# Host-turned attention weights, a reordered prologue, and the split of the second expert's weights moved in the first expert step

**Profiler page.** One profiled execution on the slowest core, in us unless ns is written; L12 is line 12 of the kernel. 1 busy time (PEld: TensorE's weight loads), 2 busy tenths in 40 slices (PEclk: granted clock), 3 DMA queues, 4 the chain that ended last, 5 costly groups with the idle time before them and its releaser, 6 DMA issues.

```text
span 2184.4 us, 50685 instructions
## 1 busy us (share of the span) xinstructions
PE 2070.1 (95%) x17484; PEld 1853.8 (85%) x17484; DVE 1635.9 (75%) x3337; ACT 1284.3 (59%) x2168; POOL 954.0 (44%) x916
## 2 busy tenths in 40 slices
PE   4799999999999998499999999999999999999998
PEld 3577777777776776399999999999999999999998
DVE  6688888888888886377777777777777777777775
ACT  1356566656556555266666666666666666666664
POOL 4134333333333342255555544455555545445552
PEclk9799999999999999699999999999999999999999
DMA  2457665666655563112411411413214133132110
GB/s 75 125 134 129 134 132 130 128 128 134 133 129 134 122 134 118 73 30 32 139 29 33 144 29 25 140 29 93 81 31 143 31 83 85 29 82 82 29 21 3
DMA packets 151103, 192.11 MB, mean 88 GB/s; under 512 B 35528, under 2 KB 132558, under 8 KB 149008
## 3 DMA queue, kind: packets, MB, share of 16 engines
q1 hardware_dynamic: 107296, 110.23, 22.5%
q0 software_dynamic: 43760, 81.27, 14.9%
HBM read 306.40 MB, written 60.85 MB: 168 GB/s over the span
## 4 chain that ended last, share of the span: by engine, by line
PE 86%; DVE 5%; ACT 3%; issue 3%; DMA 1%; SPq 1%; POOL 1%; DVEq 0%; ACTq 0%; POOLq 0%
PE bank L1406 21%; PE bank L1408 21%; PE bank L1407 21%; PE bank L1474 5%; PE bank L1413 5%; PE bank L1462 3%; PE bank L1445 3%; DVE mx L1017 2%; PE bank L1401 2%; PE bank L1585 1%; PE bank L1511 1%; ACT probs L770 1%; PE bank L1484 1%; DVE xT_lo L1001 1%; DMA kst<-parts_rows 1%
## 5 line engine op out<-in xcount | busy, mean ns | idle before, releaser
L1406 PE MATMUL bank<-xeT_hi,w_lo 128*128 128x256 f32 x2272 | 644.0, 283 | 6.4 <-DVE hid L1272 4.9
L1408 PE MATMUL bank<-xeT_hi,w_hi 128*128 128x256 f32 x2272 | 643.5, 283 | 0.0
L1407 PE MATMUL bank<-xeT_lo,w_hi 128*128 128x256 f32 x2272 | 643.0, 283 | 0.0
L1257 DVE TENSOR_TENSOR w_lo<-w_raw,w_hi 128x1024 fp32r<-128x1024 f32 x426 | 514.1, 1221 | 161.9 <-ACT w_hi L822 152.1
L822 ACT ACTIVATE w_hi<-w_raw 128x1024 fp32r<-128x1024 f32 x426 | 439.9, 1050 | 9.3 <-DMA w_raw<-in_L_ffn_W,weight_now 9.3
L1406 PEld LDWEIGHTS bank<-xeT_hi,w_lo 128*128 128x128 f32 x2272 | 433.8, 191 | 7.0 <-DVE hid L1272 5.1
L1407 PEld LDWEIGHTS bank<-xeT_lo,w_hi 128*128 128x128 f32 x2272 | 433.7, 191 | 0.0
L1408 PEld LDWEIGHTS bank<-xeT_hi,w_hi 128*128 128x128 f32 x2272 | 433.6, 191 | 0.0
L770 ACT ACTIVATE probs<-bank 128x512 f32<-128x512 f32 x512 | 297.3, 605 | 217.5 <-PE bank L1462 217.3
L1017 DVE TENSOR_REDUCE mx<-bank 128x2 f32<-128x512 f32 x512 | 342.9, 688 | 64.8 <-PE bank L1445 51.6
L1406 PE MATMUL bank<-w_hi,hid_lo 128*128 128x256 f32 x1136 | 326.9, 288 | 0.0
(11 more groups left out here) (187 smaller groups left out, 3528.3 us busy)
## 6 DMA issues: line engine op xcount, KB each, us to landing
kst<-parts_rows SPq DMA_DIRECT2D x384, 64.0 KB, 2.7
parts_rows<-qparts SPq DMA_DIRECT2D x32, 384.0 KB, 3.3
parts_rows<-kparts SPq DMA_DIRECT2D x32, 384.0 KB, 2.7
qst<-parts_rows SPq DMA_DIRECT2D x64, 192.0 KB, 3.0
x_tok<-in_x SPq DMA_DIRECT2D x32, 256.0 KB, 5.6
out_x<-x_tok SPq DMA_DIRECT2D x32, 256.0 KB, 6.5
qst<-parts_rows SPq DMA_DIRECT2D x64, 128.0 KB, 3.2
y_rows<-y_tok SPq DMA_DIRECT2D x32, 256.0 KB, 2.2
```

The costliest lines, as they stand in the source:

```text
L1257: dve.tensor_tensor(piece(w_lo[b], n), piece(w_raw[b], n), piece(w_hi[b], n), ALU.subtract)\
L1406: pe.matmul(dst, st_lo, mv_hi, start=start, stop=False)
L1407: pe.matmul(dst, st_hi, mv_lo, start=False, stop=False)
L1408: return pe.matmul(dst, st_hi, mv_hi, start=False, stop=stop)
```

**Starting point.**

| what | before |
|---|---|
| median of 3 executions | 2186.35 us (2185.01 to 2187.11) |
| the profiled execution: time, span | 2186.27 us, 2184.4 us |
| mean granted TensorE clock | 0.981 |
| TensorE busy | 2070.1 us, 95% |
| VectorE, ScalarE, GpSimd busy | 75%, 59%, 44% |
| TensorE on the chain that ended last | 86% |

**Task.**

```python
def attention(x, q_weight, k_weight, v_weight, w_weight, u_weight, styles, num_heads):   # 16 heads of 16
    def _dcoef(weight, style):
        return jax.lax.rsqrt(jnp.einsum('oi,bi->bo', jnp.square(weight), jnp.square(style)) + EPS_DM)
    s1 = styles[:, :H]
    s2 = styles[:, H:]
    x = x * s1[:, None, :]
    mu = jnp.mean(x, axis=-1, keepdims=True)
    var = jnp.mean(jnp.square(x - mu), axis=-1, keepdims=True)
    x = (x - mu) * jax.lax.rsqrt(var + EPS_IN)
    ...
    q = heads(jnp.einsum('bsh,oh->bso', x, q_weight) * q_dc[:, None, :])
    k = heads(jnp.einsum('bsh,oh->bso', x, k_weight) * k_dc[:, None, :])
    v_flat = jnp.einsum('bsh,oh->bso', x, v_weight) * v_dc[:, None, :] * s2[:, None, :]
    attn = jax.nn.softmax(jnp.einsum('bhqd,bhkd->bhqk', q, k) * scale, axis=-1)
    out = jnp.einsum('bhqk,bhkd->bhqd', attn, v)...
    out = jnp.einsum('bsh,oh->bso', out, w_weight) * w_dc[:, None, :]
    return out + jnp.einsum('bsh,oh->bso', v_flat, u_weight) * u_dc[:, None, :]

def experts(x, Wr, W1, W3, W2):              # 8192 tokens, 8 experts, top 2, 2560 places each
    logits = jnp.clip(xf @ Wr, -CLAMP, CLAMP)
    top_v, top_i = jax.lax.top_k(logits, K)
    ...
    h = jax.nn.silu(jnp.einsum('ecd,edf->ecf', xe, W1)) * jnp.einsum('ecd,edf->ecf', xe, W3)
    ye = jnp.einsum('ecf,efd->ecd', h, W2)
    ...
    out = jnp.zeros((T, D), x.dtype).at[tokens].add(wk[:, None] * yp)

x = x + experts(attention(x, ...), Wr, W1, W3, W2)   # x is (32, 256, 256), cond (32, 512)
```

**Modification.** The host hands over the five attention weights already turned (and q's and k's in the order that the stacks want), in one tensor, and the conditions turned. The transposes on TensorE, and their evictions by VectorE, go. Each weight has its own semaphore, the squares of the last two are made by ScalarE, the sums of squares stand in one bank and are read once. Sample 0 is normalised ahead of the coefficients; the two memsets of `qst` move from GpSimd to VectorE, behind that; the projections of sample 1 are placed among the scores of sample 0. In the last slots only four of the first expert's six pieces are split, the other two (VectorE's part) behind the plan. In the first expert step the six pieces of the next weights are split behind all gates.

```diff
@@ -110,7 +110,7 @@
     return count.value if count.i is None else eng.compute_val(count.value)
 
 
-def adaln_moe(nc, x, cond, wq, wk, wv, ww, wu, wr, w_rows, out):
+def adaln_moe(nc, x, cond, w_in_T, cond_T, wr, w_rows, out):
...
@@ -233,12 +233,10 @@
         slot_i = sb_attention("slot_i", [P, C, TOPK], U32)
         entry = sb_attention("entry", [P, C, TOPK, 2], I32)
 
...
         empty = o_rows[:, 0:2 * TABLE_ROWS // P].bitcast(I32).rearrange("p (n w) -> p n w", w=2)
-        cond_sb = o_rows[0:B, 2 * S:2 * S + 2 * D]
-        assert 2 * TABLE_ROWS // P <= 2 * S
         dsum = y_tok[:, :, :].rearrange("p c d -> p (c d)")[:, 0:5 * C * B].rearrange("p (n c b) -> p n c b", n=5, c=C)
...
@@ -413,17 +412,18 @@
 
         @block.sync
         def _(sp):
-            for n, w in enumerate(weights):
-                sp.dma_start(wload[n][:, :, :], w.rearrange("(c p) i -> p c i", p=P)).then_inc(w_in, 16)
-            sp.dma_start(cond_sb[:, :], cond).then_inc(small_in, 16)
-            sp.dma_start(wr_sb[:, :, :], wr.rearrange("(c p) e -> p c e", p=P)).then_inc(small_in, 16)
+            sp.dma_start(condT[:, :, :].rearrange("p n b -> p (n b)"), cond_T).then_inc(cond_in, 16)
+
+            def load_weight(n):
+                sp.dma_start(wT[n][:, :, :].rearrange("p c o -> p (c o)"), w_in_T[n]).then_inc(w_in[n], 16)
 
             def load_x(t, p):
 
                 met = ahead(sp, t - 1)
-                sp.wait_ge(const_ready, CONSTANTS)
-                sp.wait_ge(xs_ready, met)
-                sp.wait_ge(out_is_x, ((t - 1) * 16).value)
+                if not (t.i is None and t.first < 2):
+                    sp.wait_ge(const_ready, CONSTANTS)
+                    sp.wait_ge(xs_ready, met)
+                    sp.wait_ge(out_is_x, ((t - 1) * 16).value)
                 sp.dma_start(x_tok[p][:, :, :], x[bass.ds(t.value, 1), :, :].rearrange("b (c p) d -> p (b c) d", p=P))\
                     .then_inc(x_in[p], 16)
                 sp.dma_start(s1_all[p][:, :], cond[bass.ds(t.value, 1), 0:D].to_broadcast([P, D])).then_inc(x_in[p], 16)
...
@@ -480,8 +480,12 @@
                     .then_inc(out_is_x, 16)
 
             def pro():
+                load_weight(WQ)
                 load_x(Count(0), 0)
+                for n in (WK, WV, WW, WU):
+                    load_weight(n)
                 load_x(Count(1), 1)
+                sp.dma_start(wr_sb[:, :, :], wr.rearrange("(c p) e -> p c e", p=P)).then_inc(wr_in, 16)
                 copy_x(Count(0), 0)
                 copy_x(Count(1), 1)
...
@@ -550,14 +554,11 @@
             for p in (0, 1):
                 pool.memset(vaug[p][:, :, :, HD:HD + 1], 1.0).then_inc(const_ready, 1)
             pool.wait_ge(const_ready, CONSTANTS)
-            for p in (0, 1):
-                pool.memset(qst[p][KS:P, :, :], 0.0).then_inc(rows_ready, 1)
-            pool.wait_ge(rows_ready, 2)
             pool.dma_start(slots.rearrange("(p n) w -> p (n w)", p=P), empty[:, :, :].rearrange("p n w -> p (n w)"))\
                 .then_inc(table_empty, 16)
 
-            pool.wait_ge(table_empty, 16)
-            for n in range(3):
+            def weight_low(n):
+
                 pool.wait_ge(wT_hi_ready, n + 1)
                 pool.tensor_tensor(wT_lo[n][:, :, :], wT[n][:, :, :], wT_hi[n][:, :, :], ALU.subtract)\
                     .then_inc(wT_lo_ready, 1)
@@ -600,9 +601,14 @@
                             .then_inc(entries_out, 16)
 
             def pro():
-                for t, p in ((Count(0), 0), (Count(1), 1)):
-                    scale_x(t, p)
-                    inverse_root(t)
+                scale_x(Count(0), 0)
+                weight_low(WQ)
+                inverse_root(Count(0))
+                weight_low(WK)
+                weight_low(WV)
+                scale_x(Count(1), 1)
+                inverse_root(Count(1))
+                pool.wait_ge(table_empty, 16)
                 for t, p in ((Count(0), 0), (Count(1), 1)):
                     split(t, p)
...
@@ -723,11 +729,13 @@
         @block.scalar
         def _(act):
             for n in range(3):
-                act.wait_ge(set_drained, n + 2)
+                act.wait_ge(w_in[n], 16)
                 act.activation(wT_hi[n][:, :, :], wT[n][:, :, :], ACT.Copy).then_inc(wT_hi_ready, 1)
-            act.wait_ge(set_drained, 11)
+            for n in (WW, WU):
+                act.wait_ge(w_in[n], 16)
+                act.activation(squares[n][:, :, :], wT[n][:, :, :], ACT.Square).then_inc(sq_act, 1)
+            act.wait_ge(set_drained, 1)
             act.activation(dcoef_all[:, :, :, :], dsum[:, :, :, :], ACT.Sqrt).then_inc(roots_ready, 1)
-            act.wait_ge(d_ready, 3)
 
             def ev_xT(t, p):
...
@@ -802,6 +810,8 @@
             def pro():
                 for t, p in ((Count(0), 0), (Count(1), 1)):
                     ev_xT(t, p)
+                    if p == 0:
+                        act.wait_ge(d_ready, 3)
                     parts_free(t, 0)
                     first_part(t, p, "q", WQ, qparts, q1_ready)
...
@@ -884,8 +894,9 @@
 
                 def step(s, j):
                     more = exists(s, 1)
+                    early = 0 if s.i is None and s.first == 0 else PAIRS
                     for f in range(PAIRS):
-                        if more:
+                        if more and f < early:
                             split_high(s + 1, j + 1, f)
                         gate(s, f)
                         if f >= 1:
@@ -893,7 +904,7 @@
                     hidden_high(s, PAIRS - 1)
                     if more:
                         take_high(s + 1, j + 1)
-                        for n in range(PAIRS, PIECES):
+                        for n in range(early, PIECES):
                             split_high(s + 1, j + 1, n)
                     weigh_out(s, j)
 
@@ -907,6 +918,11 @@
 
             for p in (0, 1):
                 dve.memset(kst[p][KS:P, :, :], 0.0).then_inc(rows_zero, 1)
+            dve.wait_ge(cond_in, 16)
+            dve.tensor_tensor(condsq[:, :, :], condT[:, :, :], condT[:, :, :], ALU.mult).then_inc(sq_ready, 1)
+            for n in range(3):
+                dve.wait_ge(w_in[n], 16)
+                dve.tensor_tensor(squares[n][:, :, :], wT[n][:, :, :], wT[n][:, :, :], ALU.mult).then_inc(sq_ready, 1)
             dve.wait_ge(const_ready, CONSTANTS)
...
             dve.memset(base[:, 0, :], 0.0).then_inc(base_step, 1)
-            dve.wait_ge(numbers_ready, 5)
-            dve.tensor_scalar(expert_base[:, :], expert_no[:, :], float(CAP), None, ALU.mult).then_inc(d_ready, 1)
-            dve.wait_ge(set_filled, 1)
...
-                .then_inc(set_drained, 1)
-            dve.wait_ge(set_drained, 1)
-            dve.tensor_tensor(condsq[:, :, :], condT[:, :, :], condT[:, :, :], ALU.mult).then_inc(sq_ready, 1)
-            for n in range(5):
-                dve.wait_ge(set_filled, n + 2)
-                src = banks[2 + (n + 1) % 2][:, :].rearrange("p (c o) -> p c o", c=C)
-                for c in range(C):
-                    if n in (WQ, WK):
-
-                        dst = wT[n][:, c, :].rearrange("p (k d h) -> p k h d", k=C, d=HD)
-                        ins = dve.tensor_copy(dst, src[:, c, :].rearrange("p (k h d) -> p k h d", k=C, d=HD))
-                    else:
-                        ins = dve.tensor_copy(wT[n][:, c, :], src[:, c, :])
-                ins.then_inc(set_drained, 1)
-                dve.wait_ge(set_drained, n + 2)
-                dve.tensor_tensor(squares[n][:, :, :], wT[n][:, :, :], wT[n][:, :, :], ALU.mult).then_inc(sq_ready, 1)
-            for n in range(5):
-                dve.wait_ge(set_filled, n + 7)
-                ps = banks[2 + n % 2][:, 0:C * B].rearrange("p (c b) -> p c b", c=C)
-                dve.tensor_scalar(dsum[:, n, :, :], ps, 1e-8, None, ALU.add).then_inc(set_drained, 1)
-            dve.wait_ge(roots_ready, 1)
-            dve.reciprocal(dcoef_all[:, :, :, :], dcoef_all[:, :, :, :]).then_inc(newton_step, 1)
-
-            dve.wait_ge(newton_step, 1)
-            dve.tensor_tensor(dwork[:, :, :, :], dcoef_all[:, :, :, :], dcoef_all[:, :, :, :], ALU.mult)\
-                .then_inc(newton_step, 1)
-            dve.wait_ge(newton_step, 2)
-            dve.tensor_tensor(dwork[:, :, :, :], dwork[:, :, :, :], dsum[:, :, :, :], ALU.mult).then_inc(newton_step, 1)
...
             def norm_stats(t, p):
 
...
+                dve.wait_ge(set_filled, 1)
+                dve.tensor_scalar(dsum[:, :, :, :],
+                                  banks[2][:, 0:5 * C * B].rearrange("p (n c b) -> p n c b", n=5, c=C), 1e-8, None,
+                                  ALU.add).then_inc(set_drained, 1)
+                dve.wait_ge(numbers_ready, 5)
+                dve.tensor_scalar(expert_base[:, :], expert_no[:, :], float(CAP), None, ALU.mult).then_inc(d_ready, 1)
+                dve.wait_ge(roots_ready, 1)
+                dve.reciprocal(dcoef_all[:, :, :, :], dcoef_all[:, :, :, :]).then_inc(newton_step, 1)
+
```

(116 more changed lines are left out.)

**Predicted.** The prediction took two stretches to bound the time: a prologue where engines wait in turn, and the first expert step. 2186.35 - 13.6 (prologue) - 5 (experts) = 2167.7 us; it predicted 2167.5 us, range 2161 to 2174.

**After the run.** The edit saved 0.8% of the run time.

| what | before | after |
|---|---|---|
| median of 6 executions | 2186.36 us (2185.01 to 2188.59) | 2168.68 us (2163.85 to 2177.12) |
| ratio | | 0.992 (0.99 to 0.9939) |
| the profiled execution: time, span | 2186.27, 2184.4 us | 2163.85, 2162.1 us |
| mean granted TensorE clock | 0.981 | 0.986 |

The change takes off 17.7 us by the medians. The profiled execution is the quickest of the six, and has the highest clock; four others lie between 2166.29 and 2168.89. So its trace shows 22.3 us, of which about 5 are not typical; a second trace of the same kernel (in the experiments) shows 16.5.

The account below looks back on a forecast made before the run.

Parts of the forecast that it names:

- the prologue's gain: Start to slot 0: without weight transposes and with sample 0 normalised before the coefficients, slot 0 starts 13.6 us earlier.
- How early sample 0 is ready: Prologue: `xT_lo` of sample 0 ends near 22.3 us instead of 40.05, which is 17.8 us earlier.
- The memsets' place: Prologue, ahead of the coefficients: two memsets of 1.76 us each end near 16.4 us, coefficients near 21.6.
- The scores between projections: Prologue, sample 0's maxima: VectorE waits for two projections between scores; run at 41 to 61.7 us, instead of 64.7 to 75.3.
- The plan: Before the first expert: its first reader waits behind table and token transfers, so moving the plan gives nothing.
- The expert step: First expert step: gates ahead of the next expert's split remove TensorE's idle time, worth about 5.5 us; net 5.
- the loss foreseen for the late pieces: Expert step 1: its six splits start late behind the gates and may cost 0.5 us.
- The slower way: Slot 0 waits for sample 1's stack, gaining nothing; late splits delay step 1 by 7 us: about 2192 us; slower: 0.02.

**Why the prediction was right, and which of its terms were off.**

Forecast: 2167.5 us (2161 to 2174), from 13.6 us of the prologue and 5 of the experts. Measured: 2168.68 us, 17.7 us less than 2186.36.

**The cause.** Two gains, in different stretches. Slot 0 starts 12.6 to 14.4 us earlier, because the host hands over the weights already turned, so that the coefficients no longer wait for five weight transposes and their evictions, and because sample 0 is normalised ahead of the coefficients instead of behind them (`xT_lo` of sample 0, the last thing that its projections need, ends at 26.9 instead of 40.05 us). And TensorE no longer stands behind the next expert's weights in the first expert step (a wait of 4.9 us becomes one of 0.9 to 1.5 us). With the prologue alone changed the kernel took 11.6 us less than before (7.9 to 15.1), with the expert part and the plan's place alone changed 3.7 us less (1.5 to 5.7). How the prologue's gain divides between the turned weights and the new order wasn't run apart.

**How early sample 0 is ready: off by 4.6 us.** The forecast took coefficients and `xT_lo` to end at 22.3 us; the trace has 26.9. `xs` ended where it was put (8.84 against 9). The statistics, root and `xn` were put at 12.8 and ended at 16.3. The 3.8 us between the two leave little room for VectorE's operations to be longer than in the kernel before, where GpSimd stood still beside `xn`. Now GpSimd was multiplying or subtracting 128x512 beside them: a square ahead of the statistics took 2.77 us in place of 0.68, each half of `xn` 1.34 us or 1.35 in place of 0.41. The Trainium skill, page SBUF — State Buffer, section "SBUF: two separate sides", says that VectorE and GpSimd share one pair of ports, and that a VectorE operation in a 2-port mode, or one with two inputs in SBUF beside a GpSimd operation that reads SBUF, and the GpSimd operation shut each other out: whichever starts first keeps the pair for its whole instruction. This trace agrees in kind: `xn` started at 13.69, just behind GpSimd's subtraction at 13.62, and ended at 15.03, 0.15 us behind that one. The two memsets were put at 3.5 us and took 3.9 with their gaps (16.79 to 20.69). The rest of the 4.6 us are 0.5 us ahead of the first memset and 0.3 us more for the coefficients (20.72 to 26.2).

**The memsets' place.** The two memsets of `qst` stand ahead of the coefficients in VectorE's list. That they would hold them back was in the sum, and is right: with them moved behind sample 0's k the coefficients started at 16.8 instead of 20.7 us. Of these 3.9 us 1.7 were lost again before the first maxima, since the four memsets then stood in front of sample 1's `xT_lo`. That kernel took 2166.03 us, at the same ratio to the kernel before of 0.992 (0.9904 to 0.9937), so the times show neither that the rest reached the end nor that it didn't.

**The scores between projections: off by 3.8 to 5.4 us the other way.** Each row of the scores of sample 0 needs its maximum, which VectorE takes. The forecast put two of sample 1's projections between the scores and charged them 10 us, a run of maxima of 20.7 us in place of 10.64. The run took 14.5 us (46.5 to 60.9) in one execution and 16.1 (46.7 to 62.7) in another. From `xT_lo` of sample 0 to the last maximum that makes 34.0 and 35.6 us, where the forecast counted 39.4 (22.3 to 61.7) and the kernel before had 35.3. With all projections ahead of the scores again, the run began at 51.4, took 10.66 us and ended at 62.0, and the kernel took 2167.33 us against 2169.46 with the interleaved order on the same chip. So the interleaved run begins 4.9 us earlier and is interrupted for about as long: it neither cost the 10 us that the forecast charged nor bought anything that can be measured. Of 13.6 us forecast for slot 0, 12.6 and 14.4 were measured. That the size was right is luck: two errors, one in each direction, nearly cancelled.

**The plan: worth 0.85 us, not nothing.** The forecast said that moving the plan ahead of the last two splits gives nothing, as no engine waits for it. None does. But GpSimd's four table writes stand beside VectorE's work there. With the splits first, two of the writes were long: one beside the splits (1.41 us), one just behind the start of the plan's comparison of 128x568 (1.46 us). With the plan first, all four took 0.97 us. The writes took 4.8 us instead of 5.7, and the road from the last entry to the first expert transposes is 15.85 us on average over five traces instead of 16.7 over three. The times of whole kernels can't show it.

**The expert step: close, at 4.4 us of 5.** Forecast were 5.5 us won and 0.5 lost by splitting the next expert's weights behind all gates of the first step. From the expert transposes to the last output the six traces with the split behind the gates take 1256.4 us on average, the two with it between them 1260.8. Of the loss foreseen for the late pieces, 0.9 to 1.5 us of waiting for `w_lo` at step 1 are seen. What the forecast didn't name: besides the piece's copy, a table load of 1.28 us on ScalarE stood between the weights' arrival and the gate (928.39 us), and it too moved into idle time (901.08 us).

**The slower way did not come.** The fear was that sample 1's stack comes late for slot 0, and that six late pieces delay step 1 by 7 us. From 66 to 110 us TensorE waited for stack loads for 0.5 to 2.0 us in the six traces with the new prologue (0.3 us in the kernel before), and step 1 lost 1.5 us at most. Its sum doesn't come out either: 7 us on top of 2186.35 are 2193.4, not 2192.

**What the prologue gave back.** The forecast carried the prologue's gain to the end unchanged. In the trace with the prologue alone changed, slot 1 was 12.5 us earlier than before and the expert transposes only 8.7 us: one slot at 170.9 us took 28.7 us instead of 25.8, with a wait of 2.2 us for a stack load. That execution was the slowest of four, and the other traces lose at most 1.4 us there, so how often it happens is open.

**The spread.** The range was needed. Executions of the changed kernel go from 2163.85 to 2177.12 us; those of the kernel before spread over 3.6 us. In two traces of the changed kernel the first four maxima start within 0.2 us of each other, the granted clock from 50 to 60 us is 0.84 in one and 0.50 in the other, and slot 1 starts at 91.4 and at 94.1 us. The Trainium skill, page TensorE: Matmul & The Clock Gate, section "What's actually happening", says that the number of matmuls at the low clock changes from run to run of one kernel, with where its first ones fall; the two traces agree in kind. Why one execution took 2177.12 us is open: it left no trace.

**What to carry to other kernels.**

When a reordering lets VectorE and GpSimd work at the same time, cost VectorE's operations by rows that ran beside a busy GpSimd: here some took two to four times as long. Put a piece of work whose data comes late behind everything that the bottleneck engine waits for; the first step of a loop, where nothing is prefetched yet, is where that pays. Placing another sample's work between a run of short operations starts the run earlier and interrupts it: here the two cancelled, so forecast where the run ends, and not where it starts. And when a cost is moved out of the way of one piece of work, look at what stands behind its new place: here 1.7 of 3.9 us were lost at once. When the gain is near 1% and one execution differs from the next by 5 us, read two traces of the same kernel before explaining a difference between kernels.

**What the runs showed of the hardware.**

- An `xn` half on VectorE (128x256 float32) took 0.41 us alone and 1.34 us beside a GpSimd subtraction of 128x512; a 128x512 square 0.68 us alone and 2.77 us beside two GpSimd operations of 128x512 in a row; a memset of 32x2048 took 1.76 us beside one and without.
- An indirect write issued by GpSimd took 0.97 us beside most of the plan's small VectorE operations, 1.41 us beside VectorE's two splits of 128x1024, and 1.46 us where it started 0.13 us behind the start of a VectorE comparison of 128x568 with two inputs.
- The granted clock was 0.50 (the level of 1.2 GHz) from 50 to 60 us in one execution, between scores and projections broken by waits, and 0.84 in another of the same kernel; in the slots it was 1.00 (2.4 GHz) in both. By slot 1 the two were 2.8 us apart.
- Between 160 and 215 us TensorE waited for stack loads for 1.2 to 2.8 us in five of the six traces with the new prologue, and for 0.4 us in the sixth; in the kernel before it was 0.8 us. What makes the difference wasn't tried.
